# Two mixture-of-experts stages computed only for the tokens that chose each expert, with gathered rows

### What does this kernel compute?

```python
logits = x @ router_weight.T + router_bias
top_val, top_idx = jax.lax.top_k(logits, TOP_K)
top_val = jax.nn.softmax(top_val, axis=-1)
router_scores = jnp.zeros_like(logits).at[jnp.arange(T)[:, None], top_idx].set(top_val)
gate_up = jnp.einsum('th,ehd->etd', x, gate_up_proj) + gate_up_proj_bias[:, None, :]
gate = jnp.minimum(gate_up[..., ::2], LIMIT)
up = jnp.clip(gate_up[..., 1::2], -LIMIT, LIMIT)
glu = gate * jax.nn.sigmoid(gate * ALPHA)
out = jnp.einsum('etd,edh->eth', (up + 1.0) * glu, down_proj) + down_proj_bias[:, None, :]
out = (out * router_scores.T[:, :, None]).sum(axis=0)
# and outside: x = x + 0.5 * out
```

### Which lines change?

Each MoE stage first works out, on the chip, for which tokens each expert is needed. Every token has four (token, expert) pairs; the pairs of one expert are put into consecutive slots, each expert's list is filled up to a multiple of 256 slots, and 31 tiles of 256 slots are computed, the most that can be needed. After the router VectorE and TensorE compute each pair's slot, the expert of every tile, the token of every slot and the score of every slot, by one-hot matrices and matmuls of 62 or 124 columns. The normed rows are stored to a DRAM tensor, and x with the summed expert bias to another one (`sums`).

For every tile SyncE reads the expert's number and loads that expert's whole weights; GpSimd gathers 2 times 128 rows of 1 KB; TensorE turns them with four transposes and runs 24 gate and up matmuls and 12 down matmuls of 256 columns; ScalarE and VectorE split the turned rows as well as the weights and the hidden values, so that there are 31 splits of weights where there were 16; ScalarE scales the result by the slots' scores; and GpSimd adds 2 times 128 rows of 1 KB to `sums` with accumulating indirect DMAs. A tile's adding waits until that of the tile before has landed. Rows of filling slots go to 256 spare rows. At the end x is read back from `sums` in two halves, or, in the last stage, `sums` is copied to the output. The loop over the tiles is unrolled. The low parts of the gate and up weights move from GpSimd to VectorE; the low parts of the down weights stay on GpSimd. The next attention's weights are loaded after the last tile's.

```diff
-        score_rows = nc.dram_tensor("score_rows", (E, T), F32, kind="Internal").ap()
+        xn_rows, sums = (nc.dram_tensor(n, (T + 2 * P, D), F32, kind="Internal").ap() for n in ("xn_rows", "sums"))
...
+        TILE = 2 * P
+        NT = (TOPK * T + E * (TILE - 1)) // TILE
+        JH = NT * TILE // P
+        QS = TB * TOPK
...
+        def behind(eng, s, name, value):
+
+            if value > 0:
+                eng.wait_ge(*s.after(name, value))
+
+        def raw_landed(eng, s, j):
+            eng.wait_ge(*s.after(f"raw_in{j % 3}", 16 * (j // 3 + 1)))
+
+        def weights(j):
+            return wr[(j + 1) % 2]
+
+        def moe_sync(sp, s, waits, nxt):
+            def load(j):
+                behind(sp, s, "w_lo", j - 2)
+                behind(sp, s, "down_lo", j - 2)
+                e = sp.value_load(m_expert[0:1, j:j + 1], min_val=0, max_val=E - 1)
+                sp.dma_start(raw[j % 3], a["moe_w"][bass.ds(e, 1), :, :].rearrange("o p w -> p (o w)")).then_inc(s[f"raw_in{j % 3}"], 16)
+
+            for w in waits:
+                sp.wait_ge(*w)
+            sp.dma_start(route, a["route"]).then_inc(s["route_in"], 16)
+            sp.wait_ge(*s.after("normed", TB))
+            sp.dma_start(xn_rows[0:T, :].rearrange("(b p) d -> p b d", p=P), xn[:]).then_inc(s["xn_out"], 16)
+            sp.dma_start(xn_rows[T:T + TILE, :].rearrange("(b p) d -> p b d", p=P), xn[:, 0:2, :]).then_inc(s["xn_out"], 16)
+            sp.wait_ge(*s.after("experts", 1))
+            for j in range(3):
+                load(j)
+            sp.wait_ge(*s.after("x_init", 4))
+            sp.dma_start(sums[0:T, :].rearrange("(b p) d -> p b d", p=P), x[:]).then_inc(s["acc_in"], 16)
+            sp.dma_start(sums[T:T + TILE, :].rearrange("(b p) d -> p b d", p=P), x[:, 0:2, :]).then_inc(s["acc_in"], 16)
+            for j in range(3, NT):
+                load(j)
+            if nxt:
+                attn_loads(sp, nxt[1], nxt[0])
+            sp.wait_ge(*s.after("scattered", 32 * NT))
+            if nxt:
+                for n in range(NHALF):
+                    sp.dma_start(x[:, 4 * n:4 * n + 4, :], sums[n * HALF:(n + 1) * HALF, :].rearrange("(b p) d -> p b d", p=P))\
+                      .then_inc(s[f"x_back{n}"], 16)
...
+        def tokens_pe(pe, s):
+
+            for q in range(QS):
+                if q % 8 == 0:
+                    pe.wait_ge(*s.after("lo_hots", q // 8 + 1))
+                ins = pe.matmul(banks[2][:, 0:JH], lo_hot[q // 16][:, q % 16, :], token_hot[:, q, :], start=q == 0, stop=q == QS - 1)
+            ins.then_inc(s["indexed"], 1)
...
+        def hots_dve(dve, s):
+            link(dve, "dve", dve.tensor_tensor(hi_hot, bcast(r_count[:, 0:JH], 1, QS), bcast(m_hi_u, 2, JH), ALU.is_equal))
+            dve.tensor_tensor(token_hot.rearrange("p (b k) n -> p b k n", b=TB), hi_ones.rearrange("p (b k) n -> p b k n", b=TB),
+                              bcast(bcast(r_token, 2, TOPK), 3, JH), ALU.mult)
+            of_tile = m_picked.rearrange("p (j e) -> p j e", e=E)[0:1, :, 0:E - 1]
+            link(dve, "dve", dve.tensor_tensor(of_tile, bcast(m_upto[0:1, 0:E - 1], 1, 32), bcast(r_tile[0:1, :], 2, E - 1), ALU.is_le))
+            link(dve, "dve", dve.reduce_sum(m_pad[0:1, 0:32], of_tile, axis=AX_X))
+            dve.tensor_copy(m_expert[0:1, :], m_pad[0:1, 0:32]).then_inc(s["experts"], 1)
+            for i in range(4):
+                dve.tensor_tensor(lo_hot[i // 2][:, 8 * (i % 2):8 * (i % 2) + 8, :], bcast(r_count, 1, 8),
+                                  bcast(m_lo_u[:, 8 * i:8 * i + 8], 2, P), ALU.is_equal).then_inc(s["lo_hots"], 1)
...
+        def tokens_dve(dve, s):
+
+            dve.wait_ge(*s.after("indexed", 1))
+            dve.wait_ge(*s.after("experts", 1))
+            link(dve, "dve", dve.scalar_tensor_tensor(m_pad, banks[2][:, 0:JH], 0.0, r_pad, ALU.is_equal, ALU.mult))
+            dve.scalar_tensor_tensor(m_token, banks[2][:, 0:JH], -1.0, m_pad, ALU.add, ALU.add).then_inc(s["tokens"], 1)
...
+            def turn(j):
+                pe.wait_ge(*s.after(f"gathered{j % 3}", 32 * (j // 3 + 1)))
+                behind(pe, s, "x_lo", j - 1)
+                for h in range(2):
+                    for c in range(KC):
+                        ins = pe.transpose(banks[6 + j % 2][:, c * TILE + h * P:c * TILE + (h + 1) * P],
+                                           m_rows[j % 3][:, h * D + c * P:h * D + (c + 1) * P], ident[:])
+                ins.then_inc(s["x_turned"], 1)
+
+            def gate_up(j):
+                pe.wait_ge(*s.after("w_lo", j + 1))
+                pe.wait_ge(*s.after("x_lo", j + 1))
+                if j < 2:
+                    pe.wait_ge(*s.after("x_init", j + 1))
+                to = HALF * (j % 4)
+                for part, ready, freed in ((0, "gate", "clipped"), (1, "up", "up_read")):
+                    behind(pe, s, freed, j - 1)
+                    for q in range(KC):
+                        o = part * D + q * P
+                        ins = three(pe, banks[2 * part + j % 2][:, q * TILE:(q + 1) * TILE],
+                                    [lambda k: weights(j)[0][:, k * 2 * D + o:k * 2 * D + o + P],
+                                     lambda k: weights(j)[1][:, k * 2 * D + o:k * 2 * D + o + P]],
+                                    [lambda k: xt_flat[0][:, to + k * TILE:to + (k + 1) * TILE],
+                                     lambda k: xt_flat[1][:, to + k * TILE:to + (k + 1) * TILE]], range(KC))
+                    ins.then_inc(s[ready], 1)
+
+            def down(j):
+                pe.wait_ge(*s.after("down_lo", j + 1))
+                pe.wait_ge(*s.after("hid_lo", j + 1))
+                if j < 2:
+                    pe.wait_ge(*s.after("x_init", j + 3))
+                if j == 1:
+                    pe.wait_ge(*s.after("slot_scores", 1))
+                behind(pe, s, "y_done", j - 1)
+                for h in range(2):
+                    ins = three(pe, banks[4 + j % 2][:, h * D:(h + 1) * D],
+                                [lambda k: hid[j % 2][0][:, k * TILE + h * P:k * TILE + (h + 1) * P],
+                                 lambda k: hid[j % 2][1][:, k * TILE + h * P:k * TILE + (h + 1) * P]],
+                                [lambda k: weights(j)[0][:, EW + k * D:EW + (k + 1) * D],
+                                 lambda k: weights(j)[1][:, EW + k * D:EW + (k + 1) * D]], range(KC))
                 ins.then_inc(s["down"], 1)
...
+            turn(0)
+            turn(1)
+            gate_up(0)
+            for j in range(NT):
+                if j + 2 < NT:
+                    turn(j + 2)
+                if j + 1 < NT:
+                    gate_up(j + 1)
+                if j == 0:
+                    slots_pe(pe, s)
+                down(j)
...
+            def split_hi(j):
+                raw_landed(act, s, j)
+                behind(act, s, "up", j - 1)
+                act.activation(weights(j)[0][:, 0:EW], raw[j % 3][:, 0:EW], ACT.Copy).then_inc(s["w_hi"], 1)
+
+            def split_down_hi(j):
+                behind(act, s, "down", j - 1)
+                act.activation(weights(j)[0][:, EW:], raw[j % 3][:, EW + EB:], ACT.Copy).then_inc(s["down_hi"], 1)
+
+            def x_hi(j):
+                act.wait_ge(*s.after("x_turned", j + 1))
+                behind(act, s, "up", j - 3)
+                act.activation(xt_flat[0][:, HALF * (j % 4):HALF * (j % 4 + 1)], banks[6 + j % 2][:], ACT.Copy).then_inc(s["x_hi"], 1)
+
+            def y(j):
+                act.wait_ge(*s.after("down", j + 1))
+                act.wait_ge(*s.after("slot_scores", 1))
+                behind(act, s, "scattered", 32 * (j - 2))
+                for h in range(2):
+                    ins = act.activation(m_y[j % 3][:, h * D:(h + 1) * D], banks[4 + j % 2][:, h * D:(h + 1) * D], ACT.Copy,
+                                         scale=m_slot[:, 2 * j + h:2 * j + h + 1])
+                ins.then_inc(s["y_done"], 1)
...
+            for j in range(NT):
+                act.wait_ge(*s.after("clipped", j + 1))
+                behind(act, s, "product", j - 1)
+                act.activation(m_glu[j % 2], m_gate[j % 2], ACT.Gelu_apprx_sigmoid).then_inc(s["glu"], 1)
+                if j == 1:
+                    act.wait_ge(*s.after("slots", 1))
+                    act.activation(m_slot_lo, banks[SLOT_BANK][:, JH:2 * JH], ACT.Copy, scale=0.5).then_inc(s["slot_lo"], 1)
+                if j + 2 < NT:
+                    split_hi(j + 2)
+                act.wait_ge(*s.after("product", j + 1))
+                behind(act, s, "down", j - 1)
+                act.activation(hid[j % 2][0][:], m_hid[j % 2], ACT.Copy).then_inc(s["hid_hi"], 1)
+                if j + 2 < NT:
+                    x_hi(j + 2)
+                if j:
+                    y(j - 1)
+                if j + 1 < NT:
+                    split_down_hi(j + 1)
...
+            def split_lo(j):
+                dve.wait_ge(*s.after("w_hi", j + 1))
```

(152 more changed lines are left out.)

298 lines of the change are left out of this document (115 added, 183 removed).

### What did one profiled run look like?

One profiled execution on the slowest core, in us unless ns is written; L12 is line 12 of the kernel. 1 busy time (PEld: TensorE's weight loads), 2 busy tenths in 40 slices (PEclk: granted clock), 3 DMA queues, 4 the chain that ended last, 5 costly groups with the idle time before them and its releaser, 6 DMA issues. The chain is left out here.

```text
span 1268.1 us, 17688 instructions
## 1 busy us (share of the span) xinstructions
PE 1130.0 (89%) x6373; PEld 793.0 (63%) x6373; DVE 800.8 (63%) x1265; ACT 484.5 (38%) x745; POOL 431.1 (34%) x421
## 2 busy tenths in 40 slices
PE   5999678898889999999999895888888999999997
PEld 4787433443478677777777683443425777777775
DVE  6456788654244567777777655766624677777775
ACT  3343235545423233333333331445552333333332
POOL 2003574310001034555554536011010545555542
PEclk9999769868899999999999995788969999999999
DMA  4100223110010022112222004033010322212210
GB/s 148 43 1 3 50 51 53 15 39 2 1 51 1 1 102 84 63 62 83 83 83 87 1 14 84 9 52 51 3 51 3 100 83 84 83 57 67 83 58 34
DMA packets 28409, 64.02 MB, mean 50 GB/s; under 512 B 10378, under 2 KB 15130, under 8 KB 28348
## 3 DMA queue, kind: packets, MB, share of 16 engines
q1 hardware_dynamic: 23004, 56.40, 14.7%
q0 software_dynamic: 3840, 6.30, 2.8%
q10 hardware_dynamic: 1504, 0.50, 0.2%
HBM read 48.96 MB, written 1.18 MB: 40 GB/s over the span
## 5 line engine op out<-in xcount | busy, mean ns | idle before, releaser
L853 POOL TENSOR_TENSOR arena<-arena 128x512 f32<-128x512 f32 x128 | 165.3, 1291 | 302.4 <-DVE arena L837 260.9
L791 DVE TENSOR_TENSOR hid_lo<-arena,hid_hi 128x512 fp32r<-128x512 f32 x128 | 153.7, 1200 | 149.8 <-ACT hid_hi L810 149.2
L1385 DVE TENSOR_REDUCE row_max<-all_banks 128x2 f32<-128x1024 f32 (+2 forms) x192 | 177.8, 953 | 59.9 <-PE all_banks L1500 44.6
L1204 ACT ACTIVATE late_part<-all_banks 128x1024 f32<-128x1024 f32 (+1 forms) x192 | 152.2, 809 | 145.3 <-PE all_banks L1500 91.4
L421 PE MATMUL all_banks<-xt_hi,wr_hi 128*128 128x512 f32 x512 | 201.0, 393 | 2.0 <-DVE xt_lo L350 2.0
L421 PE MATMUL all_banks<-xt_hi,wr_lo 128*128 128x512 f32 x512 | 200.4, 391 | 0.0
L421 PE MATMUL all_banks<-xt_lo,wr_hi 128*128 128x512 f32 x512 | 200.4, 391 | 0.0
L810 ACT ACTIVATE hid_hi<-arena 128x512 fp32r<-128x512 f32 x128 | 81.0, 633 | 312.0 <-POOL arena L853 312.0
L421 PE MATMUL all_banks<-hid_hi,wr_hi 128*128 128x512 f32 x256 | 103.9, 406 | 26.4 <-DVE hid_lo L791 26.4
L421 PEld LDWEIGHTS all_banks<-xt_hi,wr_hi 128*128 128x128 f32 x512 | 96.9, 189 | 24.2 <-DVE xt_lo L350 2.2
L421 PEld LDWEIGHTS all_banks<-xt_lo,wr_hi 128*128 128x128 f32 x512 | 96.9, 189 | 20.2
(11 more groups left out here) (206 smaller groups left out, 1808.2 us busy)
## 6 DMA issues: line engine op xcount, KB each, us to landing
arena<-in_moe_w SPq DMA_DIRECT2D x32, 770.0 KB, 5.6
arena<-score_rows SPq DMA_DIRECT2D x32, 512.0 KB, 4.1
stacked<-turned_hi POOLq DMA_DIRECT2D x32, 64.0 KB, 3.5
stacked<-turned_hi SPq DMA_DIRECT2D x32, 64.0 KB, 3.2
late_part<-in_attn_wqkv SPq DMA_DIRECT2D x2, 768.0 KB
x<-in_x SPq DMA_DIRECT2D x1, 1024.0 KB, 6.4
arena<-in_w1t SPq DMA_DIRECT2D x1, 1024.0 KB, 8.7
arena<-in_w3t SPq DMA_DIRECT2D x1, 1024.0 KB, 11.3
```

Of the source, the lines that this page charges most:

```text
L791: dve.tensor_tensor(hid[u % 2][1][:], m_scaled[u % 2], hid[u % 2][0][:].bitcast(F32), ALU.subtract)\
L853: pool.tensor_tensor(m_scaled[u % 2], m_hid[u % 2], score_wide[par][:, n * HALF:(n + 1) * HALF], ALU.mult)\
L1204: act.activation(probs[unit % 2][:, 2 * pair:2 * pair + 2, 0:w], rings[ring_of["exp", job]][:, :, 0:w], ACT.Exp, scale=HD ** -0.5).then_in ...
L1385: dve.reduce_max(row_max[:, b, GH * g + 2 * pair:GH * g + 2 * pair + 2, c], rings[ring_of["max", job]][:, :, 0:w], axis=AX_X).then_inc(s[" ...
```

### What were the times without the change?

| what | value |
|---|---|
| measured, median of 3 | 1267.11 us (1258.64 to 1273.97) |
| the profiled execution | 1269.87 us, span 1268.1 us |
| PE (matmul) busy | 1130.0 us, 89% of the span |
| PEld (weight loads) busy | 793.0 us, 63% |
| DVE (VectorE) busy | 800.8 us, 63% |
| ACT (ScalarE) busy | 484.5 us, 38% |
| POOL (GpSimd) busy | 431.1 us, 34% |
| DMA | 64.02 MB in 28409 packets |
| mean granted TensorE clock | 0.928 of full speed |

### Did it help?

Run time went up by 2.8%.

The change made the kernel slower: a median of 1296.97 us (1293.5 to 1306.87, 10 runs) against 1264.66 us (1254.87 to 1275.74, 10 runs) of the kernel before in the same comparison. The ratio is 1.0285, 95% interval 1.0243 to 1.0326. The profiled execution has a span of 1300.4 us, against 1268.1 us.

The account below looks back on a forecast made before the run. GpSimd's 6.7 us was taken to bound a tile, 7.0 us with waits. Per stage 57 us saved less 33 us around the loop gave 24, 48 in all, plus 10 a stage for overlap: 1267 - 68, about 1200 us, range 1120 to 1320.

Parts of the forecast that it names:

- 57 us less in the loop: Tile loop of each MoE stage: 31 tiles at 7.0 us make 217 us, against about 274 us for 16 experts before.
- TensorE would no longer set the pace: Tile loop: TensorE's matmuls take 4.3 us a tile, 4.9 us with the transposes, so it stops setting the pace.
- The assumed 0.12 us per matmul of 256 columns: TensorE in the tile loop: records of about 290 ns overlap, so each matmul was taken as about 0.12 us.
- GpSimd at 6.7 us and a tile at 7.0 us: Tile loop: four indirect DMAs at 1.3 us each plus GpSimd's arithmetic make 6.7 us; with the waits 7.0 us a tile.
- taken as 1.3 us and a small bias: GpSimd's arithmetic per tile: one low part of weights at 1.3 us and a small bias, besides the indirect DMAs.
- VectorE at 5.1 to 7.1 us a tile: Tile loop: VectorE's four clips (1.6 us), product (0.7 us) and low parts (0.7 to 1.2 us per 512 columns).
- A chain of adds, two issues and a landing, near 6 us: Tile loop: the scatters form a chain, two issues and a landing, near 6 us.
- The forecast's rival, an issue time in proportion to the rows (1.96 us each): GpSimd's indirect DMAs: 9.3 us a tile, about 47 us more per stage, 1360 us; slower by over 1% had chance 0.22.
- Around the loop, 33 us a stage less 10 for overlap: Each MoE stage: about 25 us more ahead of the loop, 8 us behind it; overlap may give 10 us back.

Follow-up runs that it names:

- the kernel with fifteen tiles: Against the kernel after, each MoE stage computes only the first 15 of its 31 tiles, the work around the loop kept whole; 1015.15 us.
- small weight loads: Against the kernel after, only 128 of 1540 columns of an expert's weights are loaded from the fourth tile on; 1286.12 us, ratio to the kernel before 1.0198.

### Why was the prediction wrong?

The forecast was 1200 us, faster than before by 5%; the kernel took 1297 us, slower by 2.9%. That lies inside the range of 1120 to 1320 us, but on the side that had a chance of 0.22.

**The main cause.** The tile loops gave back too little to pay for the new work around them, and that work cost twice what was forecast. TensorE's work fell as planned, but a tile then took 8.10 us on average, for the 7.0 us forecast, and that period is set by GpSimd, which issues two gathers and two accumulating adds per tile and makes a bias and a low part of weights besides: in the profile of the kernel after its instructions stand back to back. With the adds alone turned into plain stores from another engine's queue the period fell to 5.33 us and the time to 1120.5 us; with the gathers alone turned into plain loads it fell to 6.98 us and 1236.1 us. At 8.10 us a MoE stage's loop saved 33 us (281.4 to 248.4 us from the first clip to the last low part), and the new work ahead of and behind the loop cost 2.6 + 34.8 + 13.2 us, 50.6 us for the 23 us forecast.

**Where the miss lies.** Forecast were 34 us less per stage: 57 us less in the loop and 23 us more around it. Measured in the first MoE stage were 17.6 us more. Of these 52 us of miss the loop has 24 (31 for its tiles, less 7 because the loop before took 281.4 us and not 274) and the surroundings have 28 (50.6 us for 23). So two terms failed, in about equal parts: the tile's price and the work around the loop.

**TensorE would no longer set the pace: right.** It fell from 96% busy in the expert loop to 70% in the tile loop. The assumed 0.12 us per matmul of 256 columns held: in the timeline of the kernel after they follow each other at 0.12 us.

**GpSimd at 6.7 us and a tile at 7.0 us: mis-sized.** From one low part of GpSimd to the next it measured mostly 8.0 or 8.5 us, and 8.4 us a tile in the middle of a stage. The smaller part of that is the price of an indirect DMA, estimated at 1.3 us each with no row of one to go by. A gather takes that, start to start. An accumulating add takes 1.9 us where another DMA follows it, so four alone would take 6.5 us and not 5.2; but in the kernel after they take only 5.6 us until the low part starts, which the second add's record still overlaps, so this part is 0.4 us. With GpSimd left with nothing else and the tiles adding to two tensors in turn, so that landings were out of the way, the period measured 6.88 us and the time 1204.6 us.

**The larger part is GpSimd's own arithmetic, taken as 1.3 us and a small bias.** It took 2.4 us in the shorter tiles and 2.9 us in the longer. A bias of 4 columns took 1.46 us on average where it mostly lay beside VectorE's low part of 1024 columns, and 0.27 us in the kernel with the adds made plain stores, where the two seldom met; GpSimd's low part took 1.65 and 1.09 us in the same two kernels, and VectorE's 2.35 and 1.22 us. The Trainium skill, in GPSIMD Engine Reference, section Key points, says that GpSimd shares its SBUF interfaces with VectorE and that they contend where a VectorE instruction has two SBUF inputs; the rows agree, since both low parts read two SBUF operands. From the low part's start to the gather's it is about 1.4 us without the clash (1.05 us to the bias and 0.34 us from there, in the kernel with plain stores, where the bias had not to wait for its weights), which with 5.6 us of DMAs would make 7.0 us, the tile of the forecast; that sum is my estimate, and no run took away the clash alone. The prediction gave VectorE's low parts a range of 0.7 to 1.2 us per 512 columns and GpSimd's arithmetic none.

**VectorE at 5.1 to 7.1 us a tile: the lower end was right.** With the adds made plain stores it kept a period of 5.33 us, busy 88% of the time. It set no period in the kernel after, but its low parts lengthened GpSimd's.

**A chain of adds, two issues and a landing, near 6 us: right, and it mattered only as the second limit.** In the kernel after GpSimd waited 11.9 us in all for landed adds. Once bias and low part were moved to VectorE, it waited 72.1 us and the time fell only to 1267.4 us. At the end of the first MoE stage, where no further tile is left to issue, the chain stands alone on GpSimd's timeline of the kernel after:

```profile
725.51 1.56 POOL L1021 DMA_INDIRECT sums<-arena  x1 [1.79 <-DMA sums<-arena]
727.38 1.55 POOL L1021 DMA_INDIRECT sums<-arena  x1 [0.30 <-issue]
731.61 1.55 POOL L1021 DMA_INDIRECT sums<-arena  x1 [2.68 <-DMA sums<-arena]
733.47 1.55 POOL L1021 DMA_INDIRECT sums<-arena  x1 [0.30 <-issue]
```

From one tile's first add to the next it is 6.10 us, 4.2 us of them from the second add's start to the next tile's first. Where two tiles may hold the same token the wait can't be dropped: the Trainium skill, in DMA: Bandwidth & Descriptors, section Rules for kernel authors, says that an accumulating DMA reads its destination and writes it later, and that a write landing in between is lost. No run here dropped it; with bias and low part on VectorE, the kernel that added to two tensors in turn, each with its own chain, took 1204.6 us for 1267.4, the folding of the second tensor left out.

**The forecast's rival, an issue time in proportion to the rows (1.96 us each): near for the adds, wrong for the gathers.** An add takes 1.93 us from start to start and a gather 1.3 us. The rival gave 9.3 us a tile; the average was 8.10.

**Around the loop, 33 us a stage less 10 for overlap: too low.** In the first MoE stage it was 2.6 us ahead of the router's bias add, 34.8 us from there to the first clip and 13.2 us behind the loop, 50.6 us, so 33 us would have been too low as well. Ahead of the loop the tokens of the slots are ready 22.6 us after the router's bias add, and 16.4 us more pass until the first clip, in which the first gather, the summed bias, the scores' one-hot matrices and the first splits stand behind each other. GpSimd was busy 14.3 of the last 16 us of it. TensorE's granted clock was 0.51 there, near the lower of its two levels (1.2 of 2.4 GHz), and 0.82 in the 23 us before, where the kernel before had 1.00 in its router; what that cost is not shown. Behind the loop, the last adds and the reading back of x stand in line. The 10 us taken off for overlap had no row behind them.

**What a better tile price alone would have done.** At the forecast 7.0 us a tile, 1.1 us less for 62 tiles, the kernel would have taken about 1297 - 68 = 1229 us, by my estimate. The rest of the miss is the surroundings, less what the loop before took over the forecast. Of the two kernels with periods near 7.0 us one took 1236.1 us (gathers made plain loads) and the other 1204.6 us (only DMAs on GpSimd, two tensors in turn); the second has shorter stretches behind its loops (13.5 and 15.8 us for 20.8 and 23.3) and a shorter period in its second stage (6.64 for 6.98 us). How much of the rest the second attention adds stays open, since its code did not change: it took 213.8 us before, 216.7 us in the kernel after and 207.4 us in the kernel with fifteen tiles, at granted clocks of 0.82, 0.78 and 0.85.

### What carries over to other kernels?

When work that is skipped has to be gathered and added back by rows, price the issue of every indirect DMA on the engine that issues them before the matmuls that are saved: here at least 1.3 us for a gather and 1.9 us for an accumulating add of 128 rows of 1 KB, four per tile, made 6.5 us against 4.9 us of matmuls and transposes. Keep arithmetic off that engine, and where it has some, price it by what it takes beside the other engine's two-input work (a bias of 4 columns took 1.46 us and not 0.27). Giving the adds more than one destination in turn lets landing and issue overlap; what folding them together costs is still to be measured. Count what stands once around the loop (here 51 us in the first MoE stage) against the savings of the whole loop. And look for the second limit before pricing a repair: taking the arithmetic off GpSimd gave 0.5 us a tile, and 1.2 us once the chain of landings was loosened too.

### What did the runs show of the hardware that was not expected?

- An accumulating indirect DMA of 128 rows of 1 KB held GpSimd 1.61 us, a gather of the same size 1.00 us, with 0.3 us between a DMA and the next.
- Where no further tile is left to issue, the first add of a tile started 4.2 us after the second add of the tile before had started; beside weight loads and gathers a wait for landing took up to 5.3 us.
- A GpSimd instruction of 4 columns took 1.46 us on average where it mostly lay beside a VectorE instruction that reads two SBUF operands, and 0.27 us where there was little overlap.
- The issue of an indirect DMA is lengthened too: with only DMAs on GpSimd, adds that began while VectorE made a low part of weights held it 2.06 us on average, the others 1.63 us.
- Half the bytes less on the DMA engines (158 GB/s in the kernel after between 600 and 700 us, 80 with small weight loads) was worth 0.8% of the time.
